# Quantised attention: the products with V taken for both query tiles of a head at once, and the rows written in bfloat16 straight from PSUM

## The chip, the cores and the metric

One Trainium2 chip, of which the program uses one core. The metric is the device time of one execution in microseconds. The kernel is one program of about 29,700 instructions that runs four layers of a transformer one after the other; the change touches one attention block of the third layer (L2), which takes about 460 us of the 2500 us (its two attention loops, four stages in all).

## What is computed

The layer L2 has a self attention and a cross attention over the same normalised rows. There are 16 query heads in 8 groups of 2 that share a key/value head, the head size is 128, there are 4 batches of 256 query rows, and 256 keys (self) or 512 keys (cross).

```
def _gqa(q, k, v):
    scale = 1.0 / np.sqrt(q.shape[-1])
    scores = jnp.einsum('bsghd,btgd->bghst', q, k) * scale
    p = jax.nn.softmax(scores, axis=-1)
    return jnp.einsum('bghst,btgd->bsghd', p, v)
...
core = _gqa(q, k, v).reshape(b, s, nh * d)
xout = _gqa(qx, kx, vx).reshape(b, s, nh * d)
cat = jnp.concatenate([core, xout], axis=-1)
catq = _div_clamp_fp8(cat, proj_smooth)      # divide, clip to +-448, to bfloat16, to the fp8 grid
return jnp.einsum('bsi,oi->bso', catq, wproj) * (proj_in_scale * proj_w_scale)
```

## The kernel before

**Tiles.** `attention_rows` is called four times: for the self part (`qa_self0`, `qa_self1`) and the cross part (`qa_cross0`, `qa_cross1`), each in two halves of two batches. A self tile is 128 query rows of both heads of a group against 256 keys: a score bank of 2 x 256 columns. A cross tile is 128 query rows of one head against 512 keys: a bank of 512 columns. A self half has 32 tiles, a cross half 64. Two tiles in a row are the two query tiles (QT = 2) of the same group or head. All products here are in float32, and the profile shows each such matmul as two instructions (a pair of MATMUL with a pair of LDWEIGHTS); the transposes are one each.

**A tile's way.** TensorE makes the scores; VectorE takes the negated maximum of each row (`neg_max`, L2035); ScalarE takes the exponential and its sum (`probs`, L2066); VectorE takes the reciprocal of the sum and multiplies it in (L2040, L2044); TensorE transposes the 128 x 512 block in four pieces (L2022); ScalarE copies it out of PSUM (`probs_t`, L2074); TensorE multiplies it with V (`product`, L2343 self, L2447 cross), 128 columns at a time: four matmuls a tile. V is the stationary operand, `probs_t` the moving one.

**After the product.** The outputs of 2 (self) or 4 (cross) tiles fill one bank of 512 columns. ScalarE scales it by `smooth` into the float32 buffer `rows` (`evacuate`, L2202), VectorE clips it to +-448 into bfloat16 `low` and makes the grid from it (`prepare`, L2207 to L2212), GpSimd rounds in two passes (`finish`, L2219, L2223). At the end of a half TensorE multiplies all heads with the projection weights (L2235).

**What sets the order.** Each engine's program is written out by the loop over `i`, and every engine runs its list strictly in that order. With `i` the tile whose scores are made, iteration `i` is:

- TensorE: score(i), product(i-3), transposes(i-2). The product waits for the copy of tile i-3 (semaphore `copied`).
- VectorE: maximum(i), reciprocal and multiplication(i-1), then `prepare` where an output bank has been read.
- ScalarE: exponential(i), copy(i-2), then `evacuate` where an output bank is full.

So the copy of tile i-3 stands in ScalarE's list behind the exponential of tile i-1.

Line numbers in the profile of the kernel before are those of the listing.

Of the kernel before, what the change touches and what calls it, by code (L numbers as in the profile page):

```python
# [6 lines left out]
P = 128  # L7
B, S, D = 4, 256, 256
# [3 lines left out]
HALF = 512  # L12
NH = T // HALF
QT = S // P
KC = SK // P
H = 16
# [7 lines left out]
ALU = mybir.AluOpType  # L24
# [1948 lines left out]
def attention_rows(nc, g, mem, name, tiles, segments, score, product, evacuate, prepare, finish, tiles_per_out,  # L1973
# [8 lines left out]


    W = SK // segments
    probs = mem.sbuf(name + "_probs", [P, 3, SK])
    probs_t = mem.sbuf(name + "_probs_t", [P, 2, KC, P])
    neg_max = mem.sbuf(name + "_neg_max", [P, 4, segments])
    sums = mem.sbuf(name + "_sums", [P, 4, segments])
    scores_ready, max_ready, probs_ready, inverted, divided, turned, copied = (
# [4 lines left out]
    turn_bank = lambda i: g.bank[3 + i % 2]  # L1994
    out_bank = lambda j: g.bank[5 + j % 3]
    with nc.Block() as block:
        if load_more is not None:
            @block.sync
            def _(sp):
                load_more(sp)  # L2000

        @block.tensor
        def _(pe):
            for i in range(tiles + 3):
                if i < tiles:
                    if i >= 3:
                        pe.wait_ge(probs_ready, segments * (i - 2))
                    score(i, score_bank(i)).then_inc(scores_ready, 1)
                if i >= 3:
                    t = i - 3  # L2010
                    pe.wait_ge(copied, t + 1)
                    j, k = divmod(t, tiles_per_out)
                    if k == 0 and j >= 3:
                        pe.wait_ge(out_read, j - 2)
                    product(t, k, probs_t[:, t % 2], out_bank(j)).then_inc(out_ready, 1)
                if 2 <= i < tiles + 2:
                    t = i - 2
                    pe.wait_ge(divided, segments * (t + 1))
                    if t >= 2:
                        pe.wait_ge(copied, t - 1)  # L2020
                    for c in range(KC):
                        last = nc.tensor.transpose(turn_bank(t)[:, c * P:(c + 1) * P],  # L2022
                                                   probs[:, t % 3, c * P:(c + 1) * P], g.ident[:])
                    last.then_inc(turned, 1)
            for c in range(DC):
                project_out(c, score_bank(c), finished).then_inc(projected, 1)

        @block.vector
        def _(dve):
            for i in range(tiles + 5):  # L2030
                if i < tiles:
                    dve.wait_ge(scores_ready, i + 1)
                    if i >= 4:
                        dve.wait_ge(probs_ready, segments * (i - 3))
                    nc.vector.tensor_reduce(neg_max[:, i % 4, :], score_bank(i)[:].rearrange("p (s w) -> p s w", w=W),  # L2035
                                            AX.X, ALU.max, negate=True).then_inc(max_ready, 1)
                if 1 <= i <= tiles:
                    t = i - 1
                    dve.wait_ge(probs_ready, segments * (t + 1))
                    nc.vector.reciprocal(sums[:, t % 4, :], sums[:, t % 4, :]).then_inc(inverted, 1)  # L2040
                    dve.wait_ge(inverted, t + 1)
                    for s in range(segments):
                        part = probs[:, t % 3, s * W:(s + 1) * W]
                        nc.vector.tensor_scalar(part, part, sums[:, t % 4, s:s + 1], None, ALU.mult).then_inc(divided, 1)  # L2044
                if i >= 5 and (i - 4) % tiles_per_out == 0:
                    j = (i - 4) // tiles_per_out - 1
                    dve.wait_ge(out_read, j + 1)
                    if j >= 2:
                        dve.wait_ge(finished, j - 1)
                    prepare(dve, j)  # L2050
            for c in range(DC):
                dve.wait_ge(projected, c + 1)
                add_out(c, score_bank(c)).then_inc(added, 1)

        @block.scalar
        def _(act):
            for i in range(tiles + 4):
                if i < tiles:
                    act.wait_ge(max_ready, i + 1)
                    if i >= 3:  # L2060
                        act.wait_ge(turned, i - 2)
                    if i >= 4:
                        act.wait_ge(divided, segments * (i - 3))
                    for s in range(segments):
                        cols = slice(s * W, (s + 1) * W)
                        nc.scalar.activation(probs[:, i % 3, cols], score_bank(i)[:, cols], ACT.Exp,  # L2066
                                             bias=neg_max[:, i % 4, s:s + 1],
                                             accum_out=sums[:, i % 4, s:s + 1]).then_inc(probs_ready, 1)
                if 2 <= i < tiles + 2:
                    t = i - 2  # L2070
                    act.wait_ge(turned, t + 1)
                    if t >= 2:
                        act.wait_ge(out_ready, t - 1)
                    nc.scalar.copy(probs_t[:, t % 2].rearrange("p c t -> p (c t)"), turn_bank(t)[:]).then_inc(copied, 1)  # L2074
                if i >= 4 and (i - 3) % tiles_per_out == 0:
                    j = (i - 3) // tiles_per_out - 1
                    act.wait_ge(out_ready, (j + 1) * tiles_per_out)
                    evacuate(act, j, out_bank(j)).then_inc(out_read, 1)

        @block.gpsimd  # L2080
        def _(pool):
            for i in range(tiles + 4):
                if i >= 4 and (i - 3) % tiles_per_out == 0:
                    j = (i - 3) // tiles_per_out - 1
                    if j >= 1:
                        pool.wait_ge(finished, j)
                    finish(pool, j).then_inc(finished, 1)


def quantized_attention(nc, g):  # L2090


    G = 8
    HD = P
# [3 lines left out]
    with ExitStack() as stack:  # L2098
# [16 lines left out]
        with ExitStack() as first:  # L2115
# [71 lines left out]

            def quantized_out(mem, catq, first_head, name):

                rows = mem.sbuf(f"qa_{name}_rows", [P, 2, HALF])  # L2190
                low2 = mem.sbuf(f"qa_{name}_low", [P, 2, HALF], BF16)
                grid2 = mem.sbuf(f"qa_{name}_grid", [P, 2, HALF], BF16)
                shifted = mem.sbuf(f"qa_{name}_shifted", [P, HALF])
# [1 line left out]

                def evacuate(act, j, bank):
                    b, gr = divmod(j, G)
                    if j >= 2:
                        act.wait_ge(clipped, 2 * j - 3)
                    for r in range(2):  # L2200
                        h = first_head + 2 * gr + r
                        last = nc.scalar.mul(rows[:, j % 2, r * S:(r + 1) * S], bank[:, r * S:(r + 1) * S],  # L2202
                                             smooth[:, h:h + 1])
                    return last

                def prepare(dve, j):
                    nc.vector.tensor_scalar(low2[:, j % 2], rows[:, j % 2], 448.0, -448.0, ALU.min, ALU.max).then_inc(clipped, 1)  # L2207
                    dve.wait_ge(clipped, 2 * j + 1)
                    nc.vector.tensor_scalar(grid2[:, j % 2].bitcast(U16), low2[:, j % 2].bitcast(U16), 0x7F80, None,
                                            ALU.bitwise_and).then_inc(clipped, 1)  # L2210
                    dve.wait_ge(clipped, 2 * j + 2)
                    nc.vector.tensor_scalar(grid2[:, j % 2], grid2[:, j % 2], 2.0 ** -6, 1.5 * 2.0 ** 20,  # L2212
                                            ALU.max, ALU.mult).then_inc(grid_ready, 1)
# [83 lines left out]
            for n in range(NH):  # L2297
# [38 lines left out]
                                                k[:, gr, b * S:(b + 1) * S], start=True, stop=True)  # L2336
                    return last

                def product(i, kk, probs_t, bank):
                    b, gr, qt = i // (G * QT), i // QT % G, i % QT  # L2340
                    for r in range(2):
                        for c in range(QT):
                            last = nc.tensor.matmul(bank[:, r * S + qt * P:r * S + (qt + 1) * P],  # L2343
                                                    v[:, b * QT + c, gr * HD:(gr + 1) * HD], probs_t[:, r * QT + c, :],
                                                    start=(c == 0), stop=(c == QT - 1))
                    return last
                def load_cross(sp):
                    sp.dma_start(cross_q, g.dram["qa_wqx"]).then_inc(cross_in, 16)
# [7 lines left out]
        with ExitStack() as second:  # L2356
# [36 lines left out]
            for n in range(NH):  # L2393
# [47 lines left out]
                    return nc.tensor.matmul(bank[:], qx[:, h, b * S + qt * P:b * S + (qt + 1) * P],  # L2441
                                            kx[:, h // 2, b * SK:(b + 1) * SK], start=True, stop=True)

                def product(i, kk, probs_t, bank):
                    b, h, qt = i // (H * QT), i // QT % H, i % QT
                    for c in range(KC):
                        last = nc.tensor.matmul(bank[:, kk * P:(kk + 1) * P], vx[:, b * KC + c, h // 2 * HD:(h // 2 + 1) * HD],  # L2447
                                                probs_t[:, c, :], start=(c == 0), stop=(c == KC - 1))
                    return last
                with ExitStack() as hs:  # L2450
# [664 lines left out]
```

## Time and profile before

| | |
|---|---|
| median of three runs | 2503.99 us (2503.72 to 2505.46) |
| the profiled execution's own time | 2500.9 us |
| its span | 2499.2 us |
| mean granted TensorE clock | 0.925 of full speed |
| self attention loops (two halves) | from 809.8 and from 979.6 us, some 83 us each |
| cross attention loops (two halves) | from 1213.2 and from 1496.8 us, some 149 us each |

In the profile's rows, PE is TensorE's matmuls, PEld its weight loads (LDWEIGHTS), DVE is VectorE, ACT is ScalarE, POOL is GpSimd. An arrow with L and a number names the instruction that ended a wait. Durations of matmuls are from start to a modelled end, and consecutive ones overlap; what a stream of them costs is read from one start to the next.

### The profile page before, as it was taken

What the parts mean: (1) busy time and instruction counts of PE and PEld (TensorE: products, weight loads), DVE (VectorE), ACT (ScalarE), POOL (GpSimd) and SP (SyncE); (2) the same over time, 40 slices, a digit from 0 to 9 for tenths busy, and PEclk for the clock granted to TensorE, in tenths of its full rate; (3) what the DMA queues carried; (4) which work ended last, traced back from release to release, by engine and by line L of the source; (5) the groups of instructions that cost most, each with busy time, mean ns of one, the idle gap of its engine ahead of it and who ended that gap; (6) DMA issues with size and microseconds to landing.
All of it is one profiled execution on the core that took longest, in us unless ns stands there. A gap on an engine that the chain in (4) does not pass through costs nothing. (4 is left out here: it accounts for less than half of the span.)

```text
span 2499.2 us, 29686 instructions
## 1 busy us (share of the span) xinstructions
PE 2094.8 (84%) x10628; PEld 1188.0 (48%) x10628; DVE 1187.0 (47%) x2264; ACT 1011.3 (40%) x2130; POOL 597.2 (24%) x657
## 2 busy tenths in 40 slices
PE   1989489979549999999999999989999998569653
PEld 0434347534223755754576447744556563334221
DVE  5744239442573945922565236631212111657477
ACT  1761136221237746747365646632111111327342
POOL 4410228000126332433022211214021110421022
PEclk9999789979869999999999999999899998779876
DMA  7620501010200001010000000010111100262000
GB/s 223 182 73 1 172 7 33 5 60 1 101 1 1 1 1 51 2 51 0 1 1 1 1 0 1 1 45 1 68 68 41 61 34 19 101 196 59 1 0 17
DMA packets 38019, 105.12 MB, mean 42 GB/s; under 512 B 7497, under 2 KB 20434, under 8 KB 31826
## 3 DMA queue, kind: packets, MB, share of 16 engines
q1 hardware_dynamic: 36338, 98.51, 11.8%
q0 software_dynamic: 1536, 4.72, 0.6%
q8 instruction: 86, 1.41, 0.2%
q14 instruction: 59, 0.48, 0.1%
HBM read 79.85 MB, written 23.17 MB: 41 GB/s over the span
## 5 line engine op out<-in xcount | busy, mean ns | idle before, releaser
L2447 PEld LDWEIGHTS bank<-qa_cross_probs_t,qa_vx 128*128 128x128 f32 x1024 | 123.9, 191 | 85.0 <-ACT qa_cross_probs_t L2074 85.0
L2066 ACT ACTIVATE qa_cross_probs<-bank,qa_cross_neg_max 128x512 f32<-128x512 f32 x128 | 88.1, 688 | 157.0 <-DVE qa_cross_neg_max L2035 156.9
L2447 PE MATMUL bank<-qa_cross_probs_t,qa_vx 128*128 128x128 f32 x1024 | 145.6, 285 | 4.8 <-ACT qa_cross_probs_t L2074 4.8
L2441 PE MATMUL bank<-qa_kx,qa_qx 128*128 128x512 f32 x256 | 130.5, 594 | 3.2 <-PEq L49 3.2
L2035 DVE TENSOR_REDUCE qa_cross_neg_max<-bank 128x1 f32<-128x512 f32 x128 | 88.5, 691 | 88.4 <-PE bank L2441 88.4
L2219 POOL TENSOR_TENSOR qa_cross_shifted<-qa_cross_low,qa_cross_grid 128x512 f32<-128x512 bf16 x32 | 36.9, 1153 | 278.6 <-DVE qa_cross_grid L2212 278.6
L387 DVE TENSOR_REDUCE ca_neg_max<-bank 128x2 f32<-128x1024 f32 x64 | 77.5, 1221 | 42.8 <-PE bank L311 42.6
L387 DVE TENSOR_REDUCE ia_neg_max<-bank 128x2 f32<-128x1024 f32 x64 | 77.4, 1221 | 37.9 <-PE bank L311 37.8
L1761 PE MATMUL bank<-f_w,f_hid 128*128 128x256 f32 (+1 forms) x384 | 88.9, 384 | 0.0
L311 PE MATMUL bank<-ca_k,ca_q 96*128 96x512 bf16 x128 | 53.0, 435 | 41.0 <-DMA ca_q<-q_scratch 39.3
L1811 ACT ACTIVATE f_hid<-bank,f_b 128x320 f32<-128x320 f32 x64 | 33.8, 527 | 132.5 <-PE bank L1750 132.5
L405 ACT ACTIVATE ca_probs_t<-bank 128x512 f32<-128x512 f32 x128 | 72.8, 597 | 35.0 <-PE bank L337 34.2
L405 ACT ACTIVATE ia_probs_t<-bank 128x512 f32<-128x512 f32 x128 | 72.7, 597 | 32.8 <-PE bank L337 32.0
L2066 ACT ACTIVATE qa_self_probs<-bank,qa_self_neg_max 128x256 f32<-128x256 f32 x128 | 59.5, 470 | 59.9 <-DVE qa_self_neg_max L2035 59.9
L2343 PE MATMUL bank<-qa_self_probs_t,qa_v 128*128 128x128 f32 x512 | 74.0, 288 | 10.7 <-ACT qa_self_probs_t L2074 10.4
L1878 POOL CAST f_y_parts<-f_y 128x768 bf16<-128x768 f32 x8 | 15.9, 1990 | 277.7 <-DVE f_y L1857 277.7
L1774 PE MATMUL bank<-f_hot_t,f_y_parts 128*128 128x512 bf16 (+1 forms) x288 | 77.0, 411 | 5.8 <-POOL f_y_parts L1881 5.8
L2022 PE MATMUL bank<-ident,qa_cross_probs 128*128 128x128 f32 x512 | 76.9, 273 | 1.2 <-DVE qa_cross_probs L2044 1.2
L2074 ACT COPY qa_cross_probs_t<-bank 128x512 f32<-128x512 f32 x128 | 75.0, 586 | 6.2 <-PE bank L2022 6.2
L2343 PEld LDWEIGHTS bank<-qa_self_probs_t,qa_v 128*128 128x128 f32 x512 | 61.9, 191 | 31.2 <-ACT qa_self_probs_t L2074 31.2
L2044 DVE TENSOR_SCALAR qa_self_probs<-qa_self_probs,qa_self_sums 128x256 f32<-128x256 f32 x128 | 74.5, 624 | 2.3
L1508 PE MATMUL bank<-x_normed,f_w 128*128 128x512 f32 x160 | 74.0, 609 | 0.9 <-PEq L791 0.9
(519 smaller groups left out, 4790.8 us busy)
## 6 DMA issues: line engine op xcount, KB each, us to landing
f_w<-in_f_w SPq DMA_DIRECT2D x21, 1024.0 KB, 6.8
ca_k<-k_scratch SPq DMA_DIRECT2D x8, 768.0 KB, 6.0
ia_k<-k_scratch SPq DMA_DIRECT2D x8, 768.0 KB, 5.8
f_w<-in_f_w SPq DMA_DIRECT2D x1, 3840.0 KB
k_scratch<-ca_k_parts SPq DMA_DIRECT2D x4, 768.0 KB, 3.6
ca_q<-q_scratch SPq DMA_DIRECT2D x8, 384.0 KB, 7.1
key_windows<-la_rows SPq DMA_DIRECT2D x12, 256.0 KB, 3.7
k_scratch<-ia_k_parts SPq DMA_DIRECT2D x4, 768.0 KB, 3.6
```

What stands on the lines that cost most here:

```text
L387: nc.vector.tensor_reduce(neg_max[:, n % 2, 2 * j:2 * j + 2], pair_bank(f), AX.X, ALU.max, negate=True).then_inc(max_ready, 1)
L405: nc.scalar.activation(probs_t[:, f % RING, half * HALF:(half + 1) * HALF], half_bank(i), ACT.Exp).then_inc(probs_ready, 1)
L1761: last = nc.tensor.matmul(bank(item)[0:slot_rows(c), 0:D], hid[0:rows(j), j, c * P:c * P + slot_rows(c)], wt, start=(j == 0), stop=(j == J ...
L1774: last = nc.tensor.matmul(g.bank[4 + 2 * n + d][:], y_parts[0:slot_rows(c), k, c, d * P:(d + 1) * P], hot_t[0:slot_rows(c), e % 2, c, n * ...
L2022: last = nc.tensor.transpose(turn_bank(t)[:, c * P:(c + 1) * P], probs[:, t % 3, c * P:(c + 1) * P], g.ident[:])
L2035: nc.vector.tensor_reduce(neg_max[:, i % 4, :], score_bank(i)[:].rearrange("p (s w) -> p s w", w=W), AX.X, ALU.max, negate=True).then_inc( ...
L2044: nc.vector.tensor_scalar(part, part, sums[:, t % 4, s:s + 1], None, ALU.mult).then_inc(divided, 1)
L2066: nc.scalar.activation(probs[:, i % 3, cols], score_bank(i)[:, cols], ACT.Exp, bias=neg_max[:, i % 4, s:s + 1], accum_out=sums[:, i % 4, s ...
L2074: nc.scalar.copy(probs_t[:, t % 2].rearrange("p c t -> p (c t)"), turn_bank(t)[:]).then_inc(copied, 1)
L2343: last = nc.tensor.matmul(bank[:, r * S + qt * P:r * S + (qt + 1) * P], v[:, b * QT + c, gr * HD:(gr + 1) * HD], probs_t[:, r * QT + c, :] ...
L2441: return nc.tensor.matmul(bank[:], qx[:, h, b * S + qt * P:b * S + (qt + 1) * P], kx[:, h // 2, b * SK:(b + 1) * SK], start=True, stop=True)
L2447: last = nc.tensor.matmul(bank[:, kk * P:(kk + 1) * P], vx[:, b * KC + c, h // 2 * HD:(h // 2 + 1) * HD], probs_t[:, c, :], start=(c == 0) ...
```

## The change

1. **The product is made once for two tiles.** `probs_t` has room for 2 x 128 query columns in each key block; the copies of the two tiles write its two halves. TensorE's product then stands only in every second iteration, and multiplies V with 256 columns (cross: four matmuls) or, with both heads of the group side by side, with 512 columns (self: two matmuls). It waits for the copies of both tiles.
2. **`rows` is gone.** ScalarE writes the scaled outputs into the bfloat16 `low2` at once, and VectorE clips them there in place. ScalarE now waits, from the third bank on, until GpSimd has finished the bank two back (`finished`), since `low2` is read by it.

```diff
-    probs_t = mem.sbuf(name + "_probs_t", [P, 2, KC, P])
+    probs_t = mem.sbuf(name + "_probs_t", [P, 2, KC, QT * P])
...
-                if i >= 3:
-                    t = i - 3
-                    pe.wait_ge(copied, t + 1)
-                    j, k = divmod(t, tiles_per_out)
+                if i >= 3 and (i - 2) % QT == 0:
+                    pair = (i - 3) // QT
+                    pe.wait_ge(copied, QT * (pair + 1))
+                    j, k = divmod(pair, pairs_per_out)
                     if k == 0 and j >= 3:
                         pe.wait_ge(out_read, j - 2)
-                    product(t, k, probs_t[:, t % 2], out_bank(j)).then_inc(out_ready, 1)
+                    product(pair, k, probs_t[:, pair % 2], out_bank(j)).then_inc(out_ready, 1)
...
-                    if t >= 2:
-                        act.wait_ge(out_ready, t - 1)
-                    nc.scalar.copy(probs_t[:, t % 2].rearrange("p c t -> p (c t)"), turn_bank(t)[:]).then_inc(copied, 1)
+                    pair, half = divmod(t, QT)
+                    if pair >= 2:
+                        act.wait_ge(out_ready, pair - 1)
+                    nc.scalar.copy(probs_t[:, pair % 2, :, half * P:(half + 1) * P],
+                                   turn_bank(t).rearrange("p (c t) -> p c t", t=P)).then_inc(copied, 1)
...
-                    act.wait_ge(out_ready, (j + 1) * tiles_per_out)
+                    act.wait_ge(out_ready, (j + 1) * pairs_per_out)
+                    if j >= 2:
+                        act.wait_ge(finished, j - 1)
...
-                        last = nc.scalar.mul(rows[:, j % 2, r * S:(r + 1) * S], bank[:, r * S:(r + 1) * S],
+                        last = nc.scalar.mul(low2[:, j % 2, r * S:(r + 1) * S], bank[:, r * S:(r + 1) * S],
                                              smooth[:, h:h + 1])
...
-                    nc.vector.tensor_scalar(low2[:, j % 2], rows[:, j % 2], 448.0, -448.0, ALU.min, ALU.max).then_inc(clipped, 1)
+                    nc.vector.tensor_scalar(low2[:, j % 2], low2[:, j % 2], 448.0, -448.0, ALU.min, ALU.max).then_inc(clipped, 1)
...
+                def product(pair, k, probs_t, bank):
+                    b, gr = divmod(pair, G)
+                    by_block = probs_t.rearrange("p (r c) t -> p c r t", c=QT)
+                    for c in range(QT):
+                        last = nc.tensor.matmul(bank.rearrange("p (r t) -> p r t", r=2),
+                                                v[:, b * QT + c, gr * HD:(gr + 1) * HD], by_block[:, c],
+                                                start=(c == 0), stop=(c == QT - 1))
```

The program of TensorE in the first cross half, from its first instruction on. Names: `qa_kx`, `qa_qx` are keys and queries (scores), `ident` the transposes, `qa_cross_probs_t`, `qa_vx` the product. Before:

```order
L2441 MATMUL bank<-qa_kx,qa_qx 128x512 x3
L2022 MATMUL bank<-ident,qa_cross_probs 128x128 x4
L2441 MATMUL bank<-qa_kx,qa_qx 128x512
L2447 MATMUL bank<-qa_cross_probs_t,qa_vx 128x128 x4
L2022 MATMUL bank<-ident,qa_cross_probs 128x128 x4
L2441 MATMUL bank<-qa_kx,qa_qx 128x512
L2447 MATMUL bank<-qa_cross_probs_t,qa_vx 128x128 x4
L2022 MATMUL bank<-ident,qa_cross_probs 128x128 x4
```

The same place in the changed kernel:

```order
L2443 MATMUL bank<-qa_kx,qa_qx 128x512 x3
L2023 MATMUL bank<-ident,qa_cross_probs 128x128 x4
L2443 MATMUL bank<-qa_kx,qa_qx 128x512
L2023 MATMUL bank<-ident,qa_cross_probs 128x128 x4
L2443 MATMUL bank<-qa_kx,qa_qx 128x512
L2449 MATMUL bank<-qa_cross_probs_t,qa_vx 128x256 x4
L2023 MATMUL bank<-ident,qa_cross_probs 128x128 x4
L2443 MATMUL bank<-qa_kx,qa_qx 128x512
L2023 MATMUL bank<-ident,qa_cross_probs 128x128 x4
L2443 MATMUL bank<-qa_kx,qa_qx 128x512
L2449 MATMUL bank<-qa_cross_probs_t,qa_vx 128x256 x4
```

A product stood in every iteration and now stands in every second one, twice as wide; between two products there are two scores and two transposes instead of one of each. The order of scores and transposes among themselves is as it was.

ScalarE's program at the same place, before: exponentials (`qa_cross_probs`), copies (`qa_cross_probs_t`), and the output rows (`qa_cross_rows`).

```order
L2066 ACTIVATE qa_cross_probs,qa_cross_sums<-bank,qa_cross_neg_max 128x512
L2074 COPY qa_cross_probs_t<-bank 128x512
L2066 ACTIVATE qa_cross_probs,qa_cross_sums<-bank,qa_cross_neg_max 128x512
L2074 COPY qa_cross_probs_t<-bank 128x512
L2202 ACTIVATE qa_cross_rows<-bank,qa_smooth 128x256 x2
```

The same place in the changed kernel:

```order
L2067 ACTIVATE qa_cross_probs,qa_cross_sums<-bank,qa_cross_neg_max 128x512
L2076 COPY qa_cross_probs_t<-bank 128x4x128
L2067 ACTIVATE qa_cross_probs,qa_cross_sums<-bank,qa_cross_neg_max 128x512
L2076 COPY qa_cross_probs_t<-bank 128x4x128
L2204 ACTIVATE qa_cross_low<-bank,qa_smooth 128x256 x2
```

ScalarE's order does not move: one exponential and one copy to each tile, and the output rows after the same copy. Only the shape of the copy's output and the target of the rows differ.

## Rows read from the trace of the kernel before

**Rows 1.** The page: busy time of TensorE over the whole span

```profile
PE 2094.8 (84%) x10628; PEld 1188.0 (48%) x10628; DVE 1187.0 (47%) x2264; ACT 1011.3 (40%) x2130; POOL 597.2 (24%) x657
```

**Rows 2.** Busy time by stretch: window, its length, engines, granted clock, DMA

```profile
815.00:895.00 80.00, 74.73 (x503) 62.20 (x503) 70.75 (x165) 57.31 (x182) 33.41 (x29) 1.00 0.00 1
...
1215.00:1365.00 150.00, 147.01 (x905) 104.75 (x904) 98.65 (x240) 93.46 (x224) 35.65 (x31) 1.00 0.00 1
...
1500.00:1650.00 150.00, 147.40 (x909) 105.19 (x910) 97.13 (x237) 92.19 (x222) 37.02 (x32) 1.00 0.00 1
```

**Rows 3.** Timeline of two cross tiles: start, us, engine, line, what

```profile
1342.56 1.02 PE L2441 MATMUL bank<-qa_kx,qa_qx 128*128 128x512 f32 x2
...
1343.62 0.69 DVE L2035 TENSOR_REDUCE qa_cross_neg_max<-bank 128x1 f32<-128x512 f32 x1 [0.69 <-PE bank L2441]
...
1344.35 0.69 ACT L2066 ACTIVATE qa_cross_probs<-bank,qa_cross_neg_max 128x512 f32<-128x512 f32 x1 [1.00 <-DVE qa_cross_neg_max L2035]
...
1344.83 1.02 PE L2441 MATMUL bank<-qa_kx,qa_qx 128*128 128x512 f32 x2
...
1345.03 0.59 ACT L2074 COPY qa_cross_probs_t<-bank 128x512 f32<-128x512 f32 x1
1345.67 0.97 PEld L2447 LDWEIGHTS bank<-qa_cross_probs_t,qa_vx 128*128 128x128 f32 x8 [0.64 <-ACT qa_cross_probs_t L2074]
1345.69 1.14 PE L2447 MATMUL bank<-qa_cross_probs_t,qa_vx 128*128 128x128 f32 x8
...
1346.66 0.60 PE L2022 MATMUL bank<-ident,qa_cross_probs 128*128 128x128 f32 x4
...
1347.10 1.02 PE L2441 MATMUL bank<-qa_kx,qa_qx 128*128 128x512 f32 x2
```

**Rows 4.** Waits in the first cross half: total us, times, longest

```profile
PEld bank L2447 <- ACT qa_cross_probs_t L2074: 42.5, 64, 1.2
```

**Rows 5.** Timeline of two self tiles

```profile
870.44 1.16 POOL L2219 TENSOR_TENSOR qa_self_shifted<-qa_self_low,qa_self_grid 128x512 f32<-128x512 bf16 x1 [2.61 <-DVE qa_self_grid L2212]
...
871.00 1.98 DVE L2044 TENSOR_SCALAR qa_self_probs<-qa_self_probs,qa_self_sums 128x256 f32<-128x256 f32 x2
...
871.60 1.03 PE L2335 MATMUL bank<-qa_k,qa_q 128*128 128x256 f32 x4
...
872.90 0.68 DVE L2035 TENSOR_REDUCE qa_self_neg_max<-bank 128x2 f32<-128x512 f32 x1
...
873.61 0.48 ACT L2066 ACTIVATE qa_self_probs<-bank,qa_self_neg_max 128x256 f32<-128x256 f32 x1 [0.45 <-DVE qa_self_neg_max L2035]
...
874.53 0.58 ACT L2074 COPY qa_self_probs_t<-bank 128x512 f32<-128x512 f32 x1
...
875.16 1.16 PE L2343 MATMUL bank<-qa_self_probs_t,qa_v 128*128 128x128 f32 x8 [0.23 <-ACT qa_self_probs_t L2074]
...
876.59 1.03 PE L2335 MATMUL bank<-qa_k,qa_q 128*128 128x256 f32 x4
```

**Rows 6.** First halves: first score, fourth exponential, start of the output projection

```profile
809.76 2.83 PE L2335 MATMUL bank<-qa_k,qa_q 128*128 128x256 f32 x12 [1.67 <-PEq L49]
...
815.84 0.47 ACT L2066 ACTIVATE qa_self_probs<-bank,qa_self_neg_max 128x256 f32<-128x256 f32 x1 [0.21 <-DVE qa_self_neg_max L2035]
...
893.01 19.16 PE L2235 MATMUL bank<-qa_q,qa_wp_parts 128*128 128x512 bf16 x88
...
1213.24 2.81 PE L2441 MATMUL bank<-qa_kx,qa_qx 128*128 128x512 f32 x6 [1.67 <-PEq L49]
...
1218.93 0.69 ACT L2066 ACTIVATE qa_cross_probs<-bank,qa_cross_neg_max 128x512 f32<-128x512 f32 x1 [0.45 <-DVE qa_cross_neg_max L2035]
...
1362.55 5.78 PE L2235 MATMUL bank<-qa_qx,qa_place 128*128 128x512 bf16 x26
```

**Rows 7.** VectorE's clip of one self output bank

```profile
824.29 0.42 DVE L2207 TENSOR_SCALAR qa_self_low<-qa_self_rows 128x512 bf16<-128x512 f32 x1
```

**Rows 8.** Busy time by stretch, elsewhere in the program, same columns as rows 2

```profile
760.00:770.00 10.00, 8.07 (x28) 2.96 (x27) 2.41 (x4) 9.74 (x18) 10.00 (x11) 1.00 0.01 2
```

More of the change, by code:

```diff
@@ L1984, in attention_rows @@
     W = SK // segments
+    pairs_per_out = tiles_per_out // QT
     probs = mem.sbuf(name + "_probs", [P, 3, SK])
-    probs_t = mem.sbuf(name + "_probs_t", [P, 2, KC, P])
+    probs_t = mem.sbuf(name + "_probs_t", [P, 2, KC, QT * P])
     neg_max = mem.sbuf(name + "_neg_max", [P, 4, segments])
@@ L2188, in quantized_out @@
             def quantized_out(mem, catq, first_head, name):
-                rows = mem.sbuf(f"qa_{name}_rows", [P, 2, HALF])
                 low2 = mem.sbuf(f"qa_{name}_low", [P, 2, HALF], BF16)
@@ L2197, in evacuate @@
                     b, gr = divmod(j, G)
-                    if j >= 2:
-                        act.wait_ge(clipped, 2 * j - 3)
                     for r in range(2):
                         h = first_head + 2 * gr + r
-                        last = nc.scalar.mul(rows[:, j % 2, r * S:(r + 1) * S], bank[:, r * S:(r + 1) * S],
+                        last = nc.scalar.mul(low2[:, j % 2, r * S:(r + 1) * S], bank[:, r * S:(r + 1) * S],
                                              smooth[:, h:h + 1])
@@ L2337, in score @@
                     return last
[L2339 to L2345, printed above, removed]
+                def product(pair, k, probs_t, bank):
[5 more added lines that the diff above has]
+                                                start=(c == 0), stop=(c == QT - 1))
                     return last
@@ L2442, in score, with product @@
                                             kx[:, h // 2, b * SK:(b + 1) * SK], start=True, stop=True)
-                def product(i, kk, probs_t, bank):
-                    b, h, qt = i // (H * QT), i // QT % H, i % QT
+                def product(pair, k, probs_t, bank):
+                    b, h = divmod(pair, H)
                     for c in range(KC):
-                        last = nc.tensor.matmul(bank[:, kk * P:(kk + 1) * P], vx[:, b * KC + c, h // 2 * HD:(h // 2 + 1) * HD],
+                        last = nc.tensor.matmul(bank[:, k * S:(k + 1) * S], vx[:, b * KC + c, h // 2 * HD:(h // 2 + 1) * HD],
                                                 probs_t[:, c, :], start=(c == 0), stop=(c == KC - 1))
```

## The prediction

> **What bounds the kernel now.** I read the page first: over the whole span TensorE's matmuls are busy 84% [rows 1], which is an average over some dozens of stages and decides nothing here. The table of stretches shows the stages that the change touches: in the cross loops PE is busy 147 of 150 us, in the self loop 74.7 of 80, with the full clock granted (1.00), and no other engine is above 71 of 80 [rows 2]. Taken alone that says: TensorE is the bound, and whatever shortens its stream shortens the stage. The timeline of two cross tiles says more [rows 3]. Follow one score made in an odd iteration, at 1342.56. VectorE's maximum of it starts at 1343.62 (1.06 us later), the exponential at 1344.35 (0.73), ScalarE's next copy at 1345.03 (0.68), the product that needs this copy at 1345.69 (0.66), the transposes behind the product at 1346.66 (0.97), and behind them the score two tiles on at 1347.10 (0.44). The sum, 4.54 us, is exactly two tiles. So there is a ring that closes on itself: score(i-1), maximum(i-1), exponential(i-1), copy(i-3) (which only stands behind that exponential in ScalarE's list), product(i-3), transposes(i-2), score(i+1). None of these waits for anything outside it. TensorE's own work happens to be as long: 0.97 for a product, 0.44 for the transposes, 0.86 for a score (1344.83 to 1345.69) make 2.27 a tile. Ring and stream are both full. The list of waits shows the ring too: the product's first weight load waits for the copy at every one of 64 tiles, 42.5 us in a half, 0.66 each [rows 4]; in the busy time of matmuls this is hidden because the scores ahead still run.
>
> In the self loop the same ring takes 4.99 (871.60 to 876.59): 1.30, 0.71, 0.92 (two exponentials), 0.63, then product and transposes 1.43 [rows 5]. The 1.30 in place of 1.06 is VectorE being late: its two multiplications took 1.98 us while GpSimd was in its rounding pass, and the maximum stands behind them.
>
> **The change part by part.**
>
> *The product.* Before, eight matmul instructions of 128 columns take 0.97, 0.121 each [rows 3]. After, a cross pair has eight of 256 columns. The trace has float32 matmuls of 256 columns in the self scores: four of them show the same 1.03 us [rows 5] that two of 512 show in the cross scores, and two of 512 take 0.86 from start to start [rows 3]. So eight of 256 take 1.72. A self pair has four of 512: also 1.72. Against 2 x 0.97 = 1.94, TensorE saves 0.22 a pair. With 64 cross and 32 self pairs that is 21 us of TensorE's time, and eight weight loads fewer a pair.
>
> The Trainium skill (TensorE: Matmul & The Clock Gate, section LDWEIGHTS) gives a load's time as the stationary columns over 1.2 GHz, an estimate of 0.107 us for 128 columns. By it the product before would take 8 x 0.107 = 0.86 and a pair 1.71, so nothing would be saved at all, and the ring would grow by 0.86 instead of 0.75 a pair, some 10 us more over all pairs; the row at 0.121 goes into the sum.
>
> *Where it stands.* The order of scores, transposes, exponentials and copies is as before; the product moves to even iterations only and is twice as long. The ring through the odd score passes product, transposes and the next odd score. It had one product of 0.97 in it; it now has one of 1.72. The ring through the even score, which had the other product, has none now and goes slack. Nothing else in the ring changes. Cross, two tiles: 1.06 + 0.73 + 0.68 + 0.66 + 1.72 + 0.44 = 5.29 against 4.54. TensorE's own work is 1.72 + 2 x 0.44 + 2 x 0.86 = 4.32, so it idles 0.97 a pair, in front of the product, for the copy of the odd tile.
>
> Self, two tiles: 1.06 + 0.71 + 0.92 + 0.63 + 1.72 + 0.44 = 5.48 against 4.99. I take 1.06 and not 1.30 for the maximum, because in the new order `prepare` and the multiplications ahead of the odd maximum come in the slack between product and next odd score, when GpSimd has ended. If the 0.24 stays, 14 intervals in each half cost 2 x 3.4 = 7 us more.
>
> *Fill and end.* Cross half: the first product needs the copy of tile 1, which stands behind the fourth exponential, at 5.69 us after the first score [rows 6]; plus 0.68 and 0.66 it starts at 7.0. Then 30 full intervals, 158.7. The last is short, since there are no scores: product 1.72, one set of transposes until its copy can start (0.60), two copies with 0.5 to the second, 0.66 to the product, 3.5 in all. Then the last product, 1.7. Sum 170.9; before it was 1362.55 - 1213.24 = 149.3 [rows 6]. So 21.6 more. Self half: fourth exponential at 6.08, plus 0.92 and 0.63 is 7.6; 14 intervals of 5.48 are 76.7; 3.5 and 1.7. Sum 89.5, before 83.25 [rows 6]: 6.3 more. The second halves run the same programs (PE 147.4 of 150 in the second cross half, rows as in the first [rows 2]). Twice both: 2 x 27.9 = 56 us.
>
> *Rows in bfloat16.* ScalarE's instructions stay two to a bank and of the same size; the copy writes pieces of 128 elements in place of 512 in a row. I cost both at nothing: the copy's 0.59 is in the ring, and if its new shape cost 0.05, the 88 ring intervals would pay 4 us. The clip is 0.42 [rows 7] and could become as short as 0.3; it is followed by GpSimd and not in the ring. ScalarE's new wait for `finished` has the exponentials queued behind it, and VectorE and TensorE behind those; but it waits for the bank two back, about 10 us earlier in the self loop, against two GpSimd passes of 1.16 [rows 5]. It costs nothing unless GpSimd falls 5 us behind. ScalarE's output rows (two, 0.85 us) come after the odd copy, beside the product of 1.72, and the next exponential isn't in the ring.
>
> Sum against the profiled execution: 2500.9 + 56 = 2557. The median of the runs lies 3.1 above that execution, so I forecast 2559.
>
> **The rivals.** *A. TensorE's stream is the bound, and the change does what its shape suggests.* For it: 147 of 150 us busy. Then a cross pair would take 4.32 and a self pair at best as much less, 0.22: 96 pairs x 0.22 = 21 us off, 2483. It decides if the five steps from the odd score to the product take less than the TensorE work that now lies between, 0.86 + 0.44 + 0.86 = 2.16 us. The rows say 3.13, and each step is read from a start that follows its predecessor's end at once. Only an order that differs from the programs shown could save it. 6%.
>
> *B. The half clock.* TensorE now idles nearly 1 us in 5.29, 18%, against 2% (cross) and 7% (self) today [rows 2]. In the profile a stretch with PE busy 8.07 of 10 us keeps a granted clock of 1.00 [rows 8], the nearest row to 4.32 of 5.29, so I expect the full clock. Should 1.2 GHz be granted for a tenth of the 96 pairs, each of these would take twice TensorE's 4.32, 8.6, in place of 5.3: 3.3 more, 32 us in all: 2591; for a third of the pairs, 106 us: 2665. 7%.
>
> The Trainium skill (TensorE: Matmul & The Clock Gate, A second HAM failure mode) describes kernels in which frequent short idles between groups of matmuls let the clock swing between its two levels. By that rule B would be the likely case, with the prices just worked out. The trace so far disagrees: the self loop already idles a little in each pair and shows 1.00 throughout [rows 2].
>
> *C. The loss is there but much smaller,* because loss and saving cancel: the ring would have to give back about 0.7, for instance if the copy of the odd tile were served before the exponential. Nothing in the orders does that. Result 2495 to 2530. 4%: 1 faster, 2 within 0.2%, 1 slower.
>
> **How the numbers follow.** Forecast, the ring with the long product: 83%, from 2547 (the copy or product a little cheaper, self ring gains as GpSimd's interference goes) to 2572 (interference stays, 7, copy slower, 4). The 8-in-10 range reaches a little to both rivals: 2540 to 2580. 0.2% of this kernel, 5 us, is about what a measurement can tell from no change. Faster 7%, same 2%, slower 91%.
>
> **What would show it.** In the profile of the changed kernel: an odd score to the next odd score 5.3 us in the cross loop and 5.5 in the self loop; the steps 1.06, 0.73, 0.68, 0.66 unchanged; the product to its transposes 1.72; PE waiting about 1 us for `probs_t` in front of each product; PE's busy time in the cross loop down to some 85%, at clock 1.00; the self maximum no longer late. The prediction is wrong if the product starts right behind the even score without a wait, if the clock falls in these loops, or if the eight matmuls of 256 columns take far from 1.72.

## The result

| | median | runs |
|---|---|---|
| before | 2503.85 us | 4, 2503.43 to 2505.46 |
| changed | 2567.35 us | 4, 2558.84 to 2569.95 |
| ratio | 1.0247 | 95% interval 1.0222 to 1.0271 |

The change makes the kernel 63.5 us slower. The forecast was 2559 us, range 2540 to 2580, slower with 91%.

### The profile page after: what moved, and what is told of

It is laid out like the page before. It is cut to its first block and busy times, and to the rows that moved or that the text cites. A ratio compares the mean times of both kernels' runs of the same rounds, so it can differ in the third digit from the quotient of the medians.

```text
span 2557.1 us, 27865 instructions
## 1 busy us (share of the span) xinstructions
PE 2080.2 (81%) x9711; PEld 1136.0 (44%) x9732; DVE 1141.0 (45%) x2264; ACT 1011.9 (40%) x2130; POOL 594.4 (23%) x657
## 5 line engine op out<-in xcount | busy, mean ns | idle before, releaser
L2449 PE MATMUL bank<-qa_cross_probs_t,qa_vx 128*128 128x256 f32 x512 | 127.6, 392 | 51.0 <-ACT qa_cross_probs_t L2076 51.0
L2449 PEld LDWEIGHTS bank<-qa_cross_probs_t,qa_vx 128*128 128x128 f32 x512 | 92.2, 190 | 111.4 <-ACT qa_cross_probs_t L2076 101.6
L2345 PE MATMUL bank<-qa_self_probs_t,qa_v 128*128 128x512 f32 x128 | 64.1, 623 | 33.3 <-ACT qa_self_probs_t L2076 33.3
L2023 PEld LDWEIGHTS bank<-ident,qa_cross_probs 128*128 128x128 f32 x512 | 63.6, 141 | 41.8 <-issue 31.7
L1774 PE MATMUL bank<-f_hot_t,f_y_parts 128*128 128x512 bf16 (+1 forms) x280 | 68.7, 385 | 7.3 <-POOL f_y_parts L1881 6.2
L1761 PEld LDWEIGHTS bank<-f_w,f_hid 128*128 128x128 f32 (+1 forms) x384 | 64.3, 172 | 20.4 <-issue 5.7
```

What stands on the lines that cost most here:

```text
L1761: last = nc.tensor.matmul(bank(item)[0:slot_rows(c), 0:D], hid[0:rows(j), j, c * P:c * P + slot_rows(c)], wt, start=(j == 0), stop=(j == J ...
L1774: last = nc.tensor.matmul(g.bank[4 + 2 * n + d][:], y_parts[0:slot_rows(c), k, c, d * P:(d + 1) * P], hot_t[0:slot_rows(c), e % 2, c, n * ...
L2345: last = nc.tensor.matmul(bank.rearrange("p (r t) -> p r t", r=2), v[:, b * QT + c, gr * HD:(gr + 1) * HD], by_block[:, c], start=(c == 0) ...
L2449: last = nc.tensor.matmul(bank[:, k * S:(k + 1) * S], vx[:, b * KC + c, h // 2 * HD:(h // 2 + 1) * HD], probs_t[:, c, :], start=(c == 0), ...
```

## The profile after

The profiled execution took 2558.84 us (span 2557.1), the fastest of the four. Busy time by stretch, for the same stages as in [rows 2]: window, its length, then PE, PEld, DVE, ACT, POOL, granted clock, DMA.

```profile
815.00:895.00 80.00, 64.62 (x284) 41.87 (x282) 50.15 (x155) 52.92 (x172) 30.03 (x26) 1.00 0.00 1
...
1240.00:1390.00 150.00, 128.39 (x562) 83.34 (x561) 82.33 (x210) 82.11 (x196) 30.37 (x27) 1.00 0.00 1
```

In the cross loop TensorE was busy 147 of 150 us and is now busy 128, and every other engine fell too, as in the self loop. No engine has more to do in a stretch than before: something is waited for. The clock is still the full one. Two lines of the page name the wait (busy us, mean ns of one, then idle time in front and its releaser):

```profile
L2449 PE MATMUL bank<-qa_cross_probs_t,qa_vx 128*128 128x256 f32 x512 | 127.6, 392 | 51.0 <-ACT qa_cross_probs_t L2076 51.0
...
L2345 PE MATMUL bank<-qa_self_probs_t,qa_v 128*128 128x512 f32 x128 | 64.1, 623 | 33.3 <-ACT qa_self_probs_t L2076 33.3
```

TensorE idles 84 us in front of the products for ScalarE's copy. Before, the waits of [rows 4] were on weight loads, under matmuls still running; now the matmuls have ended.

One cross pair in the timeline, the steps of [rows 3] in the new order:

```profile
1339.56 1.99 PE L2449 MATMUL bank<-qa_cross_probs_t,qa_vx 128*128 128x256 f32 x8 [0.77 <-ACT qa_cross_probs_t L2076]
...
1341.39 0.60 PE L2023 MATMUL bank<-ident,qa_cross_probs 128*128 128x128 f32 x4
...
1341.83 1.02 PE L2443 MATMUL bank<-qa_kx,qa_qx 128*128 128x512 f32 x2
...
1342.89 0.69 DVE L2036 TENSOR_REDUCE qa_cross_neg_max<-bank 128x1 f32<-128x512 f32 x1 [2.78 <-PE bank L2443]
...
1343.62 0.69 ACT L2067 ACTIVATE qa_cross_probs<-bank,qa_cross_neg_max 128x512 f32<-128x512 f32 x1 [1.00 <-DVE qa_cross_neg_max L2036]
...
1344.30 0.57 ACT L2076 COPY qa_cross_probs_t<-bank 128x512 f32<-128x512 f32 x1
...
1344.92 2.00 PE L2449 MATMUL bank<-qa_cross_probs_t,qa_vx 128*128 128x256 f32 x8 [0.77 <-ACT qa_cross_probs_t L2076]
```

Product to transposes 1.83, to the odd score 0.44, to its maximum 1.06, to the exponential 0.73, to the copy 0.68, to the next product 0.62: 5.36 us where two tiles took 4.54. All steps but the product are within 0.04 of those before. (The row shows 0.77 us of idle time in front of the product, since the ends of matmuls are modelled; read from the starts, 5.36 less the 4.32 of TensorE's own work that the prediction adds up is 1.04.) The self loop has the same picture:

```profile
856.41 1.98 PE L2345 MATMUL bank<-qa_self_probs_t,qa_v 128*128 128x512 f32 x4 [1.01 <-ACT qa_self_probs_t L2076]
...
858.24 0.60 PE L2023 MATMUL bank<-ident,qa_self_probs 128*128 128x128 f32 x4
...
858.67 1.03 PE L2337 MATMUL bank<-qa_k,qa_q 128*128 128x256 f32 x4
...
859.74 0.69 DVE L2036 TENSOR_REDUCE qa_self_neg_max<-bank 128x2 f32<-128x512 f32 x1 [1.65 <-PE bank L2337]
...
860.47 0.47 ACT L2067 ACTIVATE qa_self_probs<-bank,qa_self_neg_max 128x256 f32<-128x256 f32 x1 [1.01 <-DVE qa_self_neg_max L2036]
...
861.38 0.58 ACT L2076 COPY qa_self_probs_t<-bank 128x512 f32<-128x512 f32 x1
...
862.01 1.99 PE L2345 MATMUL bank<-qa_self_probs_t,qa_v 128*128 128x512 f32 x4 [1.01 <-ACT qa_self_probs_t L2076]
```

5.60 us in place of 4.99 in [rows 5]. The odd maximum now follows its score by 1.07, not 1.30: VectorE is no longer late.

By stage, each read from first score to output projection, as in [rows 6]: the cross halves took 173.3 each (149.3 before), the self halves 92.8 and 91.4 (83.25 before). Together 65.5 us more, twice 24.0 in the cross part, 9.5 and 8.2 in the self part. The span grew by 57.9 only, since in this one execution the stages behind the attention took 7.5 us less (from the last output projection's start at 1711.46 to the end 845.6, before 1646.11 to the end 853.1). Their instructions aren't touched. In the profiles of all the runs below, where these stages are the same too, they took between 842.7 and 853.2 us. That goes along with the granted clock: TensorE was at the 1.2 GHz level for 198 us where they took 842.7 us, for 205 in the changed kernel and for 215 in the kernel before. What makes the clock differ there stays open. The other three executions of the changed kernel, not profiled, took 2567 to 2570, nearer to the sum of the stages.

## The experiments

The theory: the product stands in a ring (odd score, maximum, exponential, the copy behind that exponential, product, transposes, next odd score), and pairing put both products into one turn of it. Rivals: the wide matmuls themselves are slow; TensorE's stream is the bound; the clock; the bfloat16 rows with their new wait. Ratios are to the kernel before, on the same chip.

| run | ratio to before | 95% interval | median us |
|---|---|---|---|
| changed kernel | 1.0247 | 1.0222 to 1.0271 | 2567.35 |
| bfloat16 rows alone | 0.9978 | 0.9963 to 0.9993 | 2497.83 |
| pair in 128-column matmuls | 1.0295 | 1.0277 to 1.0312 | 2576.15 |
| changed, product one iteration later | 0.9883 | 0.9867 to 0.9899 | 2473.68 |
| before, product one iteration later | 0.9906 | 0.9890 to 0.9922 | 2479.28 |
| changed, maximum over half the keys | 1.0156 | 1.0138 to 1.0174 | 2542.73 |
| before, product later, bfloat16 rows | 0.9900 | 0.9883 to 0.9916 | 2476.94 |
| changed, copy ahead of exponential | 0.9908 | 0.9890 to 0.9926 | 2478.09 |

The kernel before had medians of 2502.4 beside these runs.

**Bfloat16 rows alone.**

```diff
-                        last = nc.scalar.mul(rows[:, j % 2, r * S:(r + 1) * S], bank[:, r * S:(r + 1) * S],
+                        last = nc.scalar.mul(low2[:, j % 2, r * S:(r + 1) * S], bank[:, r * S:(r + 1) * S],
...
+                    if j >= 2:
+                        act.wait_ge(finished, j - 1)
```

> The kernel before with the second part of the change alone: rows written in bfloat16, clipped in place, ScalarE waiting for GpSimd's bank two back. Ring theory (the loss comes from the long product in the ring through score, maximum, exponential, copy and product): this part is outside the ring, 2504 us within 5. Rival (the new wait or the in-place clip holds ScalarE or VectorE up): a visible part of the 63 us, over 2510.

2497.83, ratio 0.9978: not slower, and the interval leaves out 1. In the old order none of the 63 us comes from here. A small gain does, 6 us under the 2504 that was expected (4.5 against the kernel before beside it). VectorE in the self loop of this run:

```profile
865.84 0.35 DVE L2044 TENSOR_SCALAR qa_self_probs<-qa_self_probs,qa_self_sums 128x256 f32<-128x256 f32 x1
866.11 0.29 DVE L2206 TENSOR_SCALAR qa_self_low<-qa_self_low 128x512 bf16<-128x512 bf16 x1
866.43 0.29 DVE L2208 TENSOR_SCALAR qa_self_grid<-qa_self_low 128x512 uint16<-128x512 uint16 x1
866.75 0.30 DVE L2211 TENSOR_SCALAR qa_self_grid<-qa_self_grid 128x512 bf16<-128x512 bf16 x1
866.96 0.68 DVE L2035 TENSOR_REDUCE qa_self_neg_max<-bank 128x2 f32<-128x512 f32 x1
...
871.82 0.69 DVE L2035 TENSOR_REDUCE qa_self_neg_max<-bank 128x2 f32<-128x512 f32 x1
```

The clip is 0.29 and not 0.42 [rows 7], and from one maximum behind `prepare` (866.96) to the next (871.82) it is 4.86, where the pair took 4.99. The reason stands in the trace of the kernel before. Its self loop, once filled, in the columns of [rows 2]:

```profile
830.00:870.00 40.00, 38.20 (x257) 32.12 (x256) 38.88 (x89) 29.90 (x97) 18.52 (x16) 1.00 0.00 1
```

VectorE is busy 38.9 of 40 us there, more than TensorE, and in its timeline no instruction starts more than 0.04 us after the end of the one ahead. (The 71 of 80 in [rows 2] take in the start of the loop.) So in the self loop before the change VectorE's own list was the bound, and whatever shortens an instruction in it shortens the pair. The self halves took 81.6 us in place of 83.25 and the cross halves 149.3 as before, 3.4 us less in all; the medians say 4.5.

**The pair in matmuls of 128 columns.**

```diff
-                    for c in range(KC):
-                        last = nc.tensor.matmul(bank[:, k * S:(k + 1) * S], vx[:, b * KC + c, h // 2 * HD:(h // 2 + 1) * HD],
-                                                probs_t[:, c, :], start=(c == 0), stop=(c == KC - 1))
+                    for qt in range(QT):
+                        for c in range(KC):
+                            last = nc.tensor.matmul(bank[:, k * S + qt * P:k * S + (qt + 1) * P],
+                                                    vx[:, b * KC + c, h // 2 * HD:(h // 2 + 1) * HD],
+                                                    probs_t[:, c, qt * P:(qt + 1) * P],
+                                                    start=(c == 0), stop=(c == KC - 1))
```

(and the same for the self product)

> The changed kernel with its order of products, but each product made in matmuls of 128 columns as before (16 instructions in a row in every second iteration). Ring theory: it is the place of the two products behind each other that costs, not their width. 16 x 0.111 + 0.10 is 1.88 us against 1.84 for the wide ones, so 2567 to 2572. Rival (matmuls of 256 and 512 columns are themselves slow, or their strided operand is): close to 2504, at most 2520.

2576.15, 1.0295: as slow as the changed kernel and a little more, 4 us above the range that was expected. The rival falls: narrow matmuls in the new order lose just as much. Two products of this run:

```profile
1343.51 2.05 PE L2453 MATMUL bank<-qa_cross_probs_t,qa_vx 128*128 128x128 f32 x16 [0.77 <-ACT qa_cross_probs_t L2076]
1345.40 0.60 PE L2023 MATMUL bank<-ident,qa_cross_probs 128*128 128x128 f32 x4
...
1348.93 2.05 PE L2453 MATMUL bank<-qa_cross_probs_t,qa_vx 128*128 128x128 f32 x16 [0.77 <-ACT qa_cross_probs_t L2076]
```

16 narrow matmuls take 1.89, 8 wide ones 1.83; the pair takes 5.42 in place of 5.36, with the same wait of 0.77. The four stages together take 5.8 us more than in the changed kernel, the medians 8.8.

**The changed kernel with the product one iteration later.**

```diff
-            for i in range(tiles + 3):
+            for i in range(tiles + 4):
...
-                if i >= 3 and (i - 2) % QT == 0:
-                    pair = (i - 3) // QT
+                if i >= 5 and (i - 3) % QT == 0:
+                    pair = (i - 4) // QT
```

> The changed kernel with the pair's product one iteration later on TensorE (behind the next odd score, so three scores and two sets of transposes lie between the odd score and the product that waits for its copy). Ring theory: TensorE's work in between is then 3.5 us against 3.1 of the steps, the wait is gone, a cross pair takes some 4.35 us; 2475 to 2490, faster than the kernel before. Rival (TensorE's stream got longer or slower by the change): no gain over the changed kernel beyond noise, 2560 or more. Clock rival (idling costs by a lower clock): between the two, about 2510.

2473.68, 0.9883, 29 us faster than before, and over 90 faster than the change as it came. TensorE in the cross loop:

```profile
1322.68 1.89 PE L2449 MATMUL bank<-qa_cross_probs_t,qa_vx 128*128 128x256 f32 x8
1324.40 0.60 PE L2023 MATMUL bank<-ident,qa_cross_probs 128*128 128x128 f32 x4
1324.84 1.02 PE L2443 MATMUL bank<-qa_kx,qa_qx 128*128 128x512 f32 x2
1325.70 0.60 PE L2023 MATMUL bank<-ident,qa_cross_probs 128*128 128x128 f32 x4
1326.14 1.02 PE L2443 MATMUL bank<-qa_kx,qa_qx 128*128 128x512 f32 x2
1327.00 1.89 PE L2449 MATMUL bank<-qa_cross_probs_t,qa_vx 128*128 128x256 f32 x8
```

No wait, 4.32 a pair: now TensorE's stream is the bound. Here a product takes 1.72, 0.11 less than behind a wait. In the self loop the interval is 4.86, and TensorE waits for something new:

```profile
850.65 0.66 PE L2023 MATMUL bank<-ident,qa_self_probs 128*128 128x128 f32 x4 [0.32 <-DVE qa_self_probs L2045]
...
855.51 0.66 PE L2023 MATMUL bank<-ident,qa_self_probs 128*128 128x128 f32 x4 [0.32 <-DVE qa_self_probs L2045]
```

It waits for VectorE's multiplications, two of which are stretched while GpSimd rounds. VectorE is again busy 38.9 of 40 us (830 to 870): with the ring cut, the self loop is back at VectorE's bound, less the 0.13 us of the clip.

**The kernel before with the product one iteration later.**

```diff
-                if i >= 3:
-                    t = i - 3
+                if i >= 4:
+                    t = i - 4
```

> The kernel before, products of single tiles in 128 columns, each one iteration later on TensorE. Ring theory: the ring gets slack, TensorE's stream of 2.25 us a tile stays, and the self loop loses its waits; 2475 to 2495. If the wide product saves only the one load that it exposes less, this is within 8 us of the changed kernel with the later product; if it saves 0.22 us a pair as the prediction had it, that one is 20 us faster than this.

2479.28, 0.9906. Most of the gain of the run before comes without any pairing. In the cross loop the pair takes 4.38 in place of 4.54 and a half 141.0 in place of 149.3: there the old kernel was tied to the ring. In the self loop a half takes 79.7 in place of 83.25, but the gain lies where the loop fills and ends. The full pair is as long as before:

```profile
850.49 0.68 DVE L2035 TENSOR_REDUCE qa_self_neg_max<-bank 128x2 f32<-128x512 f32 x1
...
855.49 0.68 DVE L2035 TENSOR_REDUCE qa_self_neg_max<-bank 128x2 f32<-128x512 f32 x1
```

5.00 us, with TensorE's ring cut and VectorE busy 38.9 of 40 us. That settles which of the two bound the self loop.

**The same with the bfloat16 rows,** so that only the width of the product is left between this run and the changed kernel with the later product.

> The kernel before with the single tiles' products one iteration later and with the bfloat16 rows: all but the wide product of the run that had the changed kernel's product later (0.9883 of before). What stays between the two is the width: by the rows, 16 x 0.111 against 8 x 0.2165 in a cross pair, 0.05 us a pair or 3 to 4 us in all: 2476 to 2479, 0.990. By the prediction's 0.22 us a pair the wide product would be worth 21 us: 2490 or more.

2476.94, 0.9900 (0.9883 to 0.9916), against 0.9883 (0.9867 to 0.9899): the intervals overlap, and the difference of 0.0017 is 4 us. In the profiles the cross half takes 140.99 narrow and 140.93 wide, the self half 78.0 narrow and 80.0 wide, so the stages as a whole show nothing in favour of width. Inside the cross loop they do: the pair takes 4.38 narrow and 4.32 wide, so the last score starts 2.2 us earlier with the wide product, and from there to the output projection it takes 8.8 us in place of 6.7, where the last products are made two tiles at a time. In the self loop both take VectorE's 4.86. 0.22 us a pair is ruled out; 0.06 a cross pair is there, and the longer end takes it back.

**The changed kernel with a shorter maximum.**

```diff
-                    nc.vector.tensor_reduce(neg_max[:, i % 4, :], score_bank(i)[:].rearrange("p (s w) -> p s w", w=W),
+                    nc.vector.tensor_reduce(neg_max[:, i % 4, :], score_bank(i)[:].rearrange("p (s w) -> p s w", w=W)[:, :, 0:W // 2],
```

> The changed kernel, but VectorE takes each row's maximum over the first half of the keys only (left out: the other half; the softmax is the same in exact arithmetic). The maximum is 0.69 us and should become some 0.4. Ring theory: the odd maximum is in the ring, each of the 88 full intervals gets 0.25 to 0.3 us shorter, 22 to 26 us in all: about 0.990 of the changed kernel, 2541 to 2546. Rival (TensorE's stream bounds): no difference, 2567.

2542.73, 1.0156: 24.6 us less than the changed kernel. The step got 0.27 shorter (0.69 to 0.42), and 88 intervals of 0.27 are 23.8:

```profile
1342.57 1.99 PE L2449 MATMUL bank<-qa_cross_probs_t,qa_vx 128*128 128x256 f32 x8 [0.51 <-ACT qa_cross_probs_t L2076]
...
1345.90 0.42 DVE L2036 TENSOR_REDUCE qa_cross_neg_max<-bank 128x1 f32<-128x256 f32 x1 [1.65 <-PE bank L2443]
...
1347.66 1.99 PE L2449 MATMUL bank<-qa_cross_probs_t,qa_vx 128*128 128x256 f32 x8 [0.51 <-ACT qa_cross_probs_t L2076]
```

The wait falls from 0.77 to 0.51, the pair from 5.36 to 5.09. VectorE is busy 82 of 150 us in this loop of the changed kernel, and yet a shorter instruction on it shortens the kernel one for one.

**The changed kernel with the copy ahead of the exponential on ScalarE.** The block of the copy moves from behind the exponential of tile i to ahead of it; TensorE's list is not touched.

```diff
             for i in range(tiles + 4):
+                if 2 <= i < tiles + 2:
+                    t = i - 2
+                    act.wait_ge(turned, t + 1)
...
                 if i < tiles:
                     act.wait_ge(max_ready, i + 1)
```

> The changed kernel, but in ScalarE's list the copy of tile i-2 stands ahead of the exponential of tile i, not behind it. TensorE's order is untouched, products of a pair one behind the other. Ring theory: the link between the odd exponential and the odd copy is cut, the wait in front of the product goes; cross pair 4.4 us, self pair about 5.0; 2480 to 2490. Rival (what costs is the pairing on TensorE itself, the 1.8 us in which it does nothing else): stays above 2550.

2478.09, 0.9908. This cuts the ring at another link, and the loss is gone too. The cross loop of this run:

```profile
1302.32 1.97 PE L2449 MATMUL bank<-qa_cross_probs_t,qa_vx 128*128 128x256 f32 x8
1304.13 0.60 PE L2023 MATMUL bank<-ident,qa_cross_probs 128*128 128x128 f32 x4
...
1306.72 1.97 PE L2449 MATMUL bank<-qa_cross_probs_t,qa_vx 128*128 128x256 f32 x8
```

4.40 a pair, 0.08 more than with the later product: here the product's first weight load still waits for a copy and the product takes 1.81, not 1.72. So it isn't the 1.8 us in which TensorE makes only products that costs, it is that the next odd score, and through ScalarE's order the next odd copy, stand behind them.

The wide products alone, with float32 rows, were not tried. That the bfloat16 rows cost nothing in the new order is read from the steps above and not from a run.

## Why the prediction held, and where it missed

**The ring in the changed kernel:** right. The steps that it read in the cross loop (1.06, 0.73, 0.68, 0.66, 0.44) are there within 0.04, and three runs each change one link (where the product stands, where the copy stands, how long the maximum is), with the result that the ring gives.

**What bounded the kernel before:** right in the cross loop but for one reading. "Ring and stream are both full" counts 0.97 for each product, and some 0.09 of that is there only because the product waits. With no wait TensorE's own pair is 4.38, so the ring of 4.54 alone was the bound. In the self loop it missed. The prediction takes 4.99 for "the same ring" with VectorE late in one step; VectorE's list without a gap was the bound there, and the interval stays 5.00 when the ring is cut. It did not hurt the forecast, since the new ring (5.60) is longer than VectorE's list, which then has gaps. That part is luck. With the maximum at 1.06 the old self ring is 4.75, and a change that had left it under 5.00 would have been hidden behind VectorE.

**The price of the product:** the step that was mis-sized. The prediction took 0.121 us for each matmul of 128 columns, 1.72 for the wide product, and so 1.72 in the ring and 0.22 a pair saved. Instruction by instruction the 0.97 of [rows 3] is 8 x 0.11 and some 0.09 once, between the first matmul and the second. The wide product has the same 0.1: 1.83 behind a wait, 1.72 where the copy is long done. In the first case its first weight load starts with the matmul, at 1339.56; in the second it starts 0.43 us ahead, at 1322.25 for a matmul at 1322.68. So two products of 0.97 became one of 1.83, TensorE saves 0.11 a pair at most, and the ring grew by 0.82 and not by 0.75. The term stands 88 times: 0.11 each is 9.7 us; 2.4 of it came back in the cross part by the step from copy to product (0.62 for 0.66, 60 times), and 1.3 came from the clock (below). 56 + 9.7 - 2.4 + 1.3 is 64.6, against 65.5 in the stages and 63.5 between the medians.

The rule of the Trainium skill (TensorE: Matmul & The Clock Gate, LDWEIGHTS), by which a load of 128 columns is an estimated 0.107 us, was the better figure: narrow matmuls follow each other every 0.111 us here. By the rule a steady stream saves nothing; the rows give 0.06 a pair.

**The self maximum:** right. 1.07 in place of 1.30.

**Fill and end:** right within 1 us a half, the first self half apart. With 5.36 and 5.60 put in, the sums give 173.0 and 91.2; measured 173.3 and 91.4. The first self half took 1.3 more than the second.

**The bfloat16 rows at nothing:** the steps of the changed kernel bear it out. The reason given, that the clip is followed by GpSimd and not in the ring, leaves out VectorE's list: that list bound the self loop, so the shorter clip gives some 4 us alone. In the changed order VectorE has gaps of up to 1.65 us, and the gain vanishes in them.

**The clock:** rival B did not come about in the loops, granted 1.00 in both. In the four stages it shows once, at the end of the first self half, behind a wait of 1.87 us for a copy. The product there and the same one in the second half:

```profile
895.60 2.54 PE L2345 MATMUL bank<-qa_self_probs_t,qa_v 128*128 128x512 f32 x4 [1.87 <-ACT qa_self_probs_t L2076]
...
1074.96 1.99 PE L2345 MATMUL bank<-qa_self_probs_t,qa_v 128*128 128x512 f32 x4 [1.87 <-ACT qa_self_probs_t L2076]
```

The stretch from 895 to 900 has a mean granted clock of 0.69, so part of it ran at 1.2 GHz, and this product takes 2.54 in place of 1.99. This interval was 4.92 us, the same one in the second half, at full clock, 3.59: the 1.3 us by which the two halves differ. The wait is 1.87 in both, so it doesn't decide alone whether the clock falls; what else does stays open. The Trainium skill (TensorE: Matmul & The Clock Gate, A second HAM failure mode) describes a kernel in which frequent short idles between groups of matmuls let the clock swing. By that the loops themselves should have shown it; with 0.77 and 1.01 idle in each pair they don't.

**Rival A** (the stream is the bound) is refuted by the 84 us of waits, but it describes what the cross loop becomes once the product stands one iteration later.

**Rival C** named as an example that the copy be served before the exponential. The last run does just that, and gives 2478, below the 2495 to 2530 that the rival was priced at: cutting the ring takes away the old kernel's wait too.

## What to carry to other kernels

An engine that is busy 98% need not be the bound: follow one item through all engines until it comes back to the same kind of instruction, and compare that ring with each engine's own work, measured where it waits for nothing. Here the cross ring was 4.54 us and TensorE's own work 4.38. Do it loop by loop, with busy times from the filled part of the loop: the self loop beside it was bound by VectorE. Merging two pieces of work into one of double length is free for the stream, but it can put both into the same turn of the ring, so give the merged piece a larger distance to what it waits for, in the same edit. Here that distance was worth over 90 us in the changed kernel, and the merging nothing in the total that could be told from noise.

## What the runs showed that was not expected

A matmul whose weight load waits for a semaphore cost some 0.1 us more than one in a stream, once per wait, at each width here. From the first matmul of a product to the second it is 0.32 against 0.22 us at 256 columns, and 0.19 (before) or 0.21 (narrow pair) against 0.11 at 128. With a wait at every tile that is a tenth of the product.

VectorE's multiplication of 128x256 float32, 0.35 us alone, takes up to 1.3 us while GpSimd is in a rounding pass. It stands in the list that sets the self loop, before the change (5.00 us a pair) and again once the ring is cut (4.86, where TensorE's own work is 4.32). From the timeline of the changed kernel with the later product:

```profile
849.28 1.31 DVE L2045 TENSOR_SCALAR qa_self_probs<-qa_self_probs,qa_self_sums 128x256 f32<-128x256 f32 x1
849.29 1.16 POOL L2225 TENSOR_TENSOR qa_q<-qa_self_shifted,qa_self_grid 128x512 bf16<-128x512 f32 x1
```

The multiplication ends at 850.59, the GpSimd pass at 850.45. The Trainium skill (SBUF — State Buffer, Who interferes with whom) describes the pair of ports that the two engines share as an exclusive lock, which the first to issue holds for a whole instruction. The rows agree in part: the stretched instruction ends 0.14 us after the GpSimd pass, but its recorded start is 0.01 us ahead of it, and so they don't show which of the two had issued first. What the loop would take without the GpSimd passes was not tried.
